# A graph network's message stage: 20 messages split beside the weighted adjacency, in a ring that TensorE addresses by register; ScalarE makes every eighth weighted onehot; the counts stay in SBUF

## The edit

- ScalarE makes the weighted onehots of tiles 7, 15, 23, ... (4 activations each); VectorE makes the other 70. The ring has 8 tiles instead of 12, and TensorE's loop takes two groups a turn instead of three, with no remainder behind the loop.
- The first 20 messages are split in the stage of the weighted adjacency: ScalarE's high halves from tile 16 on, VectorE's low halves from tile 24 on, three for each 8 tiles.
- The split messages lie in one ring of 20 tiles. TensorE's loop over the message groups takes two groups a turn instead of four, and reads which half of the ring to use into a register; the address of the moving operand is worked out from it.
- The gathers have 40 buffers, five of them in the place of the normalized nodes, and each gather from the 41st on waits for the low half 40 tiles before. The counts stay in SBUF. GpSimd gathers one tile of rows of the input before the table is ready.
- TensorE waits for VectorE's copy of the weighted adjacency only behind the message groups. The last layer's weights are loaded in two parts behind the last message group, no longer in one behind the last low half, and the late parameter rows ahead of them.

```diff
-MRING = 4 * MT
+MUN = 2
+MRING = 2 * MUN * MT
+WACT = 8
 ARING = 2 * CT_
-WUN = 3
+WUN = 2
 WRING = WUN * GT
 EARLY = 3
 
...
-        GR = 40
         GG = 5
-        gath = [a1(D * j if j < 8 else 10880 + D * (j - 8), D, T) for j in range(GR)]
...
-        hilo = [A1[0:T, at_ + D * j:at_ + D * j + D].bitcast(F16).rearrange("p (k n) -> p k n", k=2)
-                for at_, n in ((3378, 14), (2048, 4), (19072, 2)) for j in range(n)]
...
+        gath = [a1(at_ + D * j, D, T) for at_, n in ((0, 8), (2208, 13), (16000, 14), (A1_WORDS, NT)) for j in range(n)]
+        GR = len(gath)
+        HILO_AT = 10880
+        hilo = [A1[0:T, HILO_AT + D * j:HILO_AT + D * j + D].bitcast(F16).rearrange("p (k n) -> p k n", k=2)
+                for j in range(MRING)]
+        fetched_row = a1(15232, D, T)
+        hilos = A1[0:T, HILO_AT:HILO_AT + D * MRING].bitcast(F16)
...
-        wohs = [A1[0:T, at_ + NP * j:at_ + NP * j + NP].bitcast(F16).rearrange("p (k n) -> p k n", k=2)
-                for at_, n in ((3378 + 5 * NP, 6), (2048, 1), (3378, 5)) for j in range(n)]
...
+        wohs = [A1[0:T, at_:at_ + NP].bitcast(F16).rearrange("p (k n) -> p k n", k=2)
+                for at_ in [5872 + NP * (j + 1) for j in range(WRING - 1)] + [5872]]
...
-            sp.wait_ge(S("CT_act"), 2)
-            for lo, hi in SPLIT:
-                sp.dma_start(counts[lo:hi], CTf[lo:hi]).then_inc(S("CT_moved"), 16)
-
...
-            sp.wait_ge(S("lo_ready"), GR + EXTRA)
-            sp.wait_ge(S("CT_moved"), 32)
-            for lo, hi in SPLIT:
-                sp.dma_start(CTf[lo:hi], counts[lo:hi]).then_inc(S("CT_moved"), 16)
-
-            sp.wait_ge(S("lo_ready"), ET)
-            sp.dma_start(w3, w3_in).then_inc(S("w3_in"), 16)
+            sp.wait_ge(S("lo_ready"), ET - GG)
             sp.dma_start(rows_late, rows_in[EARLY:NROW].partition_broadcast(128)).then_inc(S("rows_late_in"), 16)
+            sp.wait_ge(S("split_free"), ET)
+            sp.dma_start(w3[:, 0:C * D], w3_in[:, 0:C * D]).then_inc(S("gat_in"), 16)
+            sp.dma_start(w3[:, C * D:W3COLS], w3_in[:, C * D:W3COLS]).then_inc(S("w3_in"), 16)
             sp.wait_ge(S("hn_ready"), 3)
...
+            pool.indirect_dma_start(fetched_row, None, x_in, bass.IndirectOffsetOnAxis(edgei[:, 0, 0:1], 0)
+                                    ).then_inc(S("row_fetched"), 16)
+            pool.wait_ge(S("row_fetched"), 16)
             pool.wait_ge(S("table_ready"), 1)
 
             for t in range(ET):
-                if t in range(GR, GR + EXTRA, GG):
-                    pool.wait_ge(S(f"gathered{(t - GR) // GG}"), 16 * GG)
-                if t == GR + NT:
-                    pool.wait_ge(S("CT_moved"), 32)
-                if t >= GR + EXTRA:
+                if t >= GR:
+                    if t % GG == 0:
+                        pool.wait_ge(S(f"gathered{t % GR // GG}"), 16 * GG)
                     pool.wait_ge(S("lo_ready"), t - GR + 1)
-                pool.indirect_dma_start(gath_of(t // GR, t % GR), None, table.rearrange("r n f -> (r n) f"),
+                pool.indirect_dma_start(gath[t % GR], None, table.rearrange("r n f -> (r n) f"),
                                         bass.IndirectOffsetOnAxis(idx[:, t:t + 1], 0)
                                         ).then_inc(S(f"gathered{t % GR // GG}"), 16)
...
+            def high_message(t):
+
+                if t % GG == 0:
+                    act.wait_ge(S(f"gathered{t % GR // GG}"), 16 * GG * (t // GR + 1))
+                if t >= MRING:
+                    act.wait_ge(S("split_free"), t - MRING + 1)
+                act.activation(hilo[t % MRING][:, 0], gath[t % GR], ACT.Copy, scale=edgew[:, 1, t:t + 1]
+                               ).then_inc(S("hi_ready"), 1)
+
+            def equal_sources(t):
+
+                if t == WACT - 1:
+                    act.wait_ge(S("y_stored0"), 32 * R // 2)
+                    act.wait_ge(S("y_stored1"), 32 * R // 2)
+                else:
+                    act.wait_ge(S("wonehots_act"), t // WACT)
+                link(act.activation(equal, iota[0:T, :], ACT.Abs, scale=-1.0, bias=edgef[:, 0, t:t + 1]))
+                link(act.activation(equal, equal, ACT.Relu, scale=-1.0, bias=1.0))
+
+            def weighted_onehot(t):
+
+                act.wait_ge(S("wohs_used"), t + 1)
+                for k in range(2):
+                    last = act.activation(wohs[t % WRING][:, k], equal, ACT.Copy, scale=wsplit[:, k, t:t + 1])
+                last.then_inc(S("wonehots_act"), 1)
+
+            for i in range(ET // WACT):
+                equal_sources(WACT * i + WACT - 1)
+                if i >= 2:
+                    for t in range(3 * (i - 2), min(3 * (i - 1), MRING)):
+                        high_message(t)
+                weighted_onehot(WACT * i + WACT - 1)
             act.wait_ge(S("adjacency_done"), 2)
             act.activation(squares(AwTf, 0, 12), adjacency(0, 12), ACT.Copy).then_inc(S("AwT_act"), 1)
...
-            act.wait_ge(S("edgew_in"), 16)
-            with act.Fori(0, ET // GR) as i:
-                for j in range(GR):
-                    t = i * GR + j
-                    if j % GG == 0:
-                        act.wait_ge(S(f"gathered{j // GG}"), 16 * GG * (i + 1))
-                    act.wait_ge(S("split_free"), t + 1)
-                    act.activation(hilo[j % MRING][:, 0], gath_of(i, j), ACT.Copy, scale=edgew[:, 1, ds(t, 1)]
-                                   ).then_inc(S("hi_ready"), 1)
+            for t in range(MRING, ET):
+                high_message(t)
...
-            act.wait_ge(S("w3_in"), 16)
+            act.wait_ge(S("gat_in"), 16)
...
-            def weighted_groups(i, count):
-
-                for u in range(count):
-                    pe.wait_ge(S("wonehots"), GT * (i * WUN + u + 1))
+            with pe.Fori(0, GROUPS // WUN) as i:
+                for u in range(WUN):
+                    pe.wait_ge(S("wonehots"), i * (WACT - 1) + GT * (u + 1) - u)
+                    if u == WUN - 1:
+                        pe.wait_ge(S("wonehots_act"), i + 1)
                     add_edges(1, i, u, [[wohs[GT * u + j][:, k] for k in range(2)] for j in range(GT)], un=WUN)
                     close(0).then_inc(S("wohs_used"), GT)
...
-            pe.wait_ge(S("AwT_dve"), 1)
-
             clear(range(3))
             pe.wait_ge(S("reached_ready"), 2)
-            pe.sem_inc(S("split_free"), MRING)
-            with pe.Fori(0, MGROUPS // UN) as i:
-                for u in range(UN):
-                    pe.wait_ge(S("hi_ready"), MT * (i * UN + u + 1))
-                    pe.wait_ge(S("lo_ready"), MT * (i * UN + u + 1))
+            with pe.Fori(0, MGROUPS // MUN) as i:
+                half = pe.value_load(halves[0:1, ds(i, 1)], min_val=0, max_val=1)
+                for u in range(MUN):
+                    pe.wait_ge(S("hi_ready"), MT * (i * MUN + u + 1))
+                    pe.wait_ge(S("lo_ready"), MT * (i * MUN + u + 1))
 
                     def add(d):
                         for j in range(MT * u, MT * (u + 1)):
                             for k in range(2):
-                                mm(PS[0:T, d * D:d * D + D], ohd[:, ds(i * (UN * MT * NP) + (j * NP + d * T), T)],
-                                   hilo[j % MRING][:, k], start=False, stop=False, skip_group_check=True)
+                                mm(PS[0:T, d * D:d * D + D], ohd[:, ds(i * (MUN * MT * NP) + (j * NP + d * T), T)],
+                                   hilos[:, ds(half * (MUN * MT * 2 * D) + (2 * j + k) * D, D)], start=False, stop=False, skip_group_check=True)
 
                     for_reached(2, i, u, add)
                     close(0).then_inc(S("split_free"), MT)
...
+            pe.wait_ge(S("AwT_dve"), 1)
...
-            pe.wait_ge(S("w3_in"), 16)
...
+            pe.wait_ge(S("w3_in"), 16)
...
-            pack(2, bits, MGROUPS, UN)
+            pack(2, bits, MGROUPS, MUN)
+            dve.memset(halves[:, 0:MGROUPS // MUN:2], 0)
+            link(dve.memset(halves[:, 1:MGROUPS // MUN:2], 1))
...
-                for j in range(count):
-                    t = i * WRING + j
-                    dve.wait_ge(S("wohs_used"), t + 1)
-                    if j == 7:
-                        dve.wait_ge(S("y_stored0"), 32 * R // 2)
-                        dve.wait_ge(S("y_stored1"), 32 * R // 2)
-                    for k in range(2):
-                        last = dve.tensor_scalar(wohs[j][:, k], iota[0:T, :], edgef[:, 0, ds(t, 1)],
-                                                 wsplit[:, k, ds(t, 1)], ALU.is_equal, ALU.mult)
-                    last.then_inc(S("wonehots"), 1)
-
-            with dve.Fori(0, ET // WRING) as i:
-                weighted_onehots(i, WRING)
-            weighted_onehots(ET // WRING, ET % WRING)
+            def weighted_onehot(t):
+
+                dve.wait_ge(S("wohs_used"), t + 1)
+                for k in range(2):
```

(98 more changed lines are left out.)

## The computation

```python
h = jnp.maximum(_layernorm(x, axis=-1), 0.0)
x = x + _L1_gnn_ref(h, edge_weight1, weight, gate_weight, src, dst, rel_type)
#   all_msg = einsum('nf,rfo->rno', h, weight); msg = all_msg[rel_type, src] * norm * gate
#   agg = segment_sum(msg, dst, num_segments=n_nodes); relu(agg)
h = jnp.maximum(_layernorm(x, axis=-1), 0.0)
x = x + _L2_gnn_ref(h, edge_weight, Wp, bp, W1, b1, W2, b2, src, dst)
#   hp = relu(h @ Wp.T + bp) ** 2
#   agg = segment_sum(edge_vals[:, None] * hp[src], dst, num_segments=N) ** 0.5
```

## Baseline

| what | us |
|---|---|
| median of 3 runs (lowest, highest) | 624.82 (624.38, 626.02) |
| the profiled execution: its time, its span | 621.6, 619.8 |
| busy in the span: TensorE, VectorE, ScalarE, GpSimd | 462.3, 433.2, 237.0, 168.0 |
| gathers (L448): 80, mean of one; idle before them | 1.33; 140.5 |
| weighted onehots (L1511): 160, median of one, first and last start | 0.435; 221.6, 303.6 |
| register operations of L1016's weight loads: 100, median of one | 0.046 |
| VectorE's copy of the weighted adjacency (L1519), start, duration | 315.47, 1.85 |
| first gather, last gather (start) | 226.18, 363.39 |
| last group of L1016 (start, duration) | 372.41, 2.39 |

### Profiler output for the unedited kernel

How to read it: one execution, slowest core, us unless ns; L and a number is a source line. 1 busy time by engine, 2 the same in 40 slices (tenths; PEclk the granted TensorE clock), 3 DMA queues, 4 the chain that set the end, 5 groups by cost and what they waited for, 6 DMA issues and landing times.

```text
span 619.8 us, 11005 instructions
## 1 busy us (share of the span) xinstructions
PE 462.3 (75%) x3779; PEld 363.5 (59%) x3780; DVE 433.2 (70%) x865; ACT 237.0 (38%) x358; POOL 168.0 (27%) x128
## 2 busy tenths in 40 slices
PE   1688788995799967776657657949898588679781
PEld 0488675665799957776636544526543344348551
DVE  7575776333555485978458447968899999995866
ACT  5445551410344310000058442227973556743421
POOL 0000000200000038888848840000000178871200
PEclk9988979999599998999968967969979598999986
DMA  6000002003278733333322655000000000000001
GB/s 186 2 2 0 1 1 69 1 1 115 71 229 276 247 100 87 83 84 84 84 86 54 161 101 241 1 1 1 1 1 0 1 1 0 0 1 2 0 1 41
DMA packets 18435, 37.47 MB, mean 60 GB/s; under 512 B 8885, under 2 KB 10929, under 8 KB 17633
## 3 DMA queue, kind: packets, MB, share of 16 engines
q1 hardware_dynamic: 8155, 26.58, 13.3%
q0 software_dynamic: 10240, 10.33, 6.9%
HBM read 24.38 MB, written 12.44 MB: 59 GB/s over the span
## 4 chain that ended last, share of the span: by engine, by line
PE 49%; DVE 25%; issue 12%; ACT 8%; DMA 3%; POOL 1%; DVEq 1%; ACTq 0%; SPq 0%; PEld 0%; POOLq 0%; PEldq 0%
PE PS L878 16%; PE PS L975 9%; PE PS L808 6%; PE PS L919 5%; DVE A L1682 3%; DMA A<-table,idx 2%; PE PS L1016 2%; DVE A L1619 2%; PE PS L818 2%; PE PS L1140 2%; DVE A L1511 2%; ACT A L650 2%; DVE PS L1675 2%; PE PS L799 2%; PE PS L1180 1%
## 5 line engine op out<-in xcount | busy, mean ns | idle before, releaser
L448 POOL DMA_INDIRECT A<-table,idx x80 | 106.4, 1330 | 140.5 <-issue 128.6
L878 PE MATMUL PS<-A 125*125 (+1 forms) x1520 | 111.4, 237 | 33.6 <-issue 21.4
L878 PEld LDWEIGHTS PS<-A 125*125 125x125 f16 x1520 | 107.5, 150 | 37.5 <-issue 37.5
L478 POOL TENSOR_TENSOR A<-A 128x625 f32<-128x625 f32 x31 | 39.7, 1292 | 140.6 <-ACT A L752 123.7
L1511 DVE TENSOR_SCALAR A<-iota,edgef,A 125x626 f16<-125x626 f16 x160 | 63.7, 471 | 19.2 <-PE PS L865 18.7
L808 PE MATMUL PS<-A 128*125 128x256 f16 (+1 forms) x350 | 49.9, 299 | 9.1 <-ACT A L769 3.5
L975 PE MATMUL PS<-A 128*125 128x256 f16 x480 | 54.4, 276 | 2.1 <-DVE A L1466 2.1
L975 PEld LDWEIGHTS PS<-A 128*125 128x125 f16 x480 | 54.2, 138 | 2.2 <-issue 2.2
L808 PEld LDWEIGHTS PS<-A 128*125 128x125 f16 (+1 forms) x350 | 43.8, 148 | 13.3 <-DVE A L1453 3.9
L1016 PE MATMUL PS<-A 125*125 125x256 f16 x200 | 34.5, 341 | 18.9 <-issue 8.4
L1140 PE MATMUL PS<-A,ident 128*128 128x512 f32 (+3 forms) x136 | 45.6, 464 | 2.9 <-ACT A L723 1.6
(11 more groups left out here) (273 smaller groups left out, 780.8 us busy)
## 6 DMA issues: line engine op xcount, KB each, us to landing
table<-A SPq DMA_DIRECT2D x16, 560.0 KB
A<-in_w SPq DMA_DIRECT2D x16, 256.0 KB, 4.0
A<-in_w SPq DMA_DIRECT2D x1, 2560.0 KB, 9.0
A<-in_w SPq DMA_DIRECT2D x1, 1536.0 KB, 8.5
counts<-A SPq DMA_DIRECT2D x1, 1367.2 KB
A<-counts SPq DMA_DIRECT2D x1, 1367.2 KB
A<-table,idx POOLq DMA_INDIRECT x80, 3.9
A<-in_rows SPq DMA_DIRECT2D x1, 1280.0 KB, 11.9
```

Source lines behind the costliest of these rows:

```text
L448: pool.indirect_dma_start(gath_of(t // GR, t % GR), None, table.rearrange("r n f -> (r n) f"), bass.IndirectOffsetOnAxis(idx[:, t:t + 1], ...
L478: pool.tensor_tensor(hc[:, c], hss[n % 2][:, c], Cs[:, n % 2], ALU.mult).then_inc(S("hc_ready"), 1)
L878: mm(PS[0:T, at_:at_ + T], src_[:, s * T:s * T + T], onehot, start=False, stop=False, skip_group_check=True)
```

## A guess before measuring

TensorE was taken to lead the adjacency and, with its issue gaps, to bound the message stage. Starting 5.5 us earlier, that stage would end near 368 us, 7 us earlier, with later stages moving along: 617.5 us, range 609 to 626.

## Measured

The edit cost 2.6% of the run time.

| | median us | lowest, highest | ratio to before, 95% interval |
|---|---|---|---|
| before | 624.60 | 623.71, 626.02 | |
| changed | 642.29 | 639.15, 642.75 | 1.0262 (1.0223 to 1.0301) |

The change makes the kernel 17.7 us slower; forecast were 617.5 us and a range of 609 to 626.

What follows compares the result with a forecast made beforehand.

Steps and rivals of the forecast that it cites:

- two register loads every second group and a register operation per matmul add perhaps 2 us: Message stage on TensorE: the new register instructions were to add perhaps 2 us, moving its end from near 366 to near 368 us.
- The prediction's way to be slower: Register addresses bare in TensorE's queue 9 us, dearer loop turn 3 to 5 us, short ring 3 us: about 631 us; chance 0.18.
- almost half of the 3.1 us per group were gaps of issue: Message stage before the change: 13 groups took 321.6 to 362 us, 3.1 us each, almost half of it issue gaps.
- The start of the message stage: First message group on TensorE: forecast 5.5 us earlier, from -2.5 us in the weighted adjacency and about -3 us of waits.
- The wait between the adjacency and the first message group: Before the first message group: no more waiting for VectorE's copy (1.85 us) or the first splits (2.71 us), about -3 us.
- The term of -2.5 us for the weighted adjacency: Weighted adjacency: loop remainder gone, about -4.5 us; ten turns instead of six and a shorter ring give back about 2 us.
- The gathers did as forecast: GpSimd's gathers: no 8.28 us stall; the last could start near 348 us instead of 363.39 us, its group ending near 359 us.
- 366 us before its additions: End of the message stage: sixteen groups from 316 us at the old pace of 3.1 us each, before the new register instructions.

## Review

### Why the prediction was wrong

The main cause of the slower kernel is the register address of the matmuls' moving operand. With the same loop, the half still loaded, but a fixed tile as moving operand (which leaves out the sum of the messages and no wait) the kernel took 624.40 us instead of 642.29 us: 17.9 us for 200 matmuls, 0.09 us each. Without the load of the ring's half as well it took 618.07 us: another 6.3 us. With four groups a turn and fixed addresses it took 613.28 us: the loop's four additional turns are the last 4.8 us, or 3.1 us by the stages in the traces. Together these are 29.0 us; the rest of the change is worth -11 to -12 us (613.28 us against 624.60 to 625.54 us before). With four groups a turn and the register address kept, the kernel that does read the messages took 635.85 us, 22.6 us more than with fixed addresses, so it is the address and not the place of the fixed tile.

The failed step is the term "two register loads every second group and a register operation per matmul add perhaps 2 us". The register operations and the load of the half alone measured 24.2 us (17.9 + 6.3), and the additional turns, whose load of the word is the second of those register loads, 3 to 5 us more. The prediction's way to be slower named these parts at 9 us for 200 operations and 3 to 5 us for the turns, and ended at 631 us; it was the right mechanism at half its size. Two errors made it small.

- The operations were priced at their own duration of 46 ns. The trace of the changed kernel counts 218 register operations at the message matmuls where before there were 100, so 118 more, and 17.9 us divided by 118 is 0.15 us each. In a group of ten matmuls the sequencer reached the branches 1.6 us after its first register operation with the register address, and 0.8 us after it without. The Trainium skill (Perfetto Trace Analysis, Sequencer-only Instruction) says that for such an operation the profile shows the execution alone, and that fetching and decoding it lie ahead of its start. The trace agrees in so far as the ten operations of such a group start about 0.16 us apart (321.3 to 322.7 us) and are shown with 0.046 us; the issue of the matmuls lies between them too, and how the 0.15 us divide, no run shows.
- They were taken to be hidden behind the array. But the sequencer, with its tests of five bits and its register operations a group, set the pace of most of the stage before the change already. The prediction had the sign of it: almost half of the 3.1 us per group were gaps of issue. Two measurements bear it out. Without the register address, groups of one square started 2.60 us apart with bursts of 2.39 us at half clock and 2.59 us apart with bursts of 1.30 us at full clock, so the array was not the limit. And from its first to its thirteenth message group the kernel before took 37.3 us (321.62 to 358.95), and the changed kernel with fixed addresses and four groups a turn, whose first 20 messages were split ahead, 37.0 us (317.86 to 354.83), so to have them ready gained nothing there:

```profile
317.86 2.14 PE L1026 MATMUL PS<-A 125*125 125x256 f16 x10 [0.31 <-issue]
...
354.83 3.74 PE L1026 MATMUL PS<-A 125*125 125x256 f16 x20 [2.11 <-DVE A L1523]
...
363.45 1.30 PE L1026 MATMUL PS<-A 125*125 125x256 f16 x10 [1.25 <-issue]
```

The start of the message stage was forecast 5.5 us earlier and came 6.1 us earlier in the one trace of the changed kernel, but in part by luck. The wait between the adjacency and the first message group, forecast 3 us shorter, is 3.55 us and was 6.15 us; in the five kernels that share this part of the change it was 2.6 to 3.5 us. That term was right. The term of -2.5 us for the weighted adjacency was not: it took 89.4 us (222.57 to 311.98) where it took 90.0 us (225.42 to 315.47), and 89.4 to 93.1 us in the five others. The loop's remainder with its gap of 3.32 us is gone, and yet the stage as a whole is not shorter; what took its gain, no run separates. The other 2.9 us of the 6.1 us are an earlier start of the adjacency, which the prediction did not have; in the five others it started between 223.2 and 226.6 us.

The gathers did as forecast: the last one started at 350.34 us against a forecast of near 348 us, and 363.39 us before. They bound nothing afterwards, because TensorE was behind. What they are worth shows with fixed addresses and four groups a turn: from the thirteenth group to the start of the last, that kernel took 8.6 us (354.83 to 363.45), and the kernel before, whose last gathers came late, 13.5 us (358.95 to 372.41). Its stage took 46.9 us, 2.9 us a group, and ended at 364.75 us where the prediction had 366 us before its additions. Of the pace of the old instructions, then, the reading was right; it was the new instructions that were not costed.

The low clock was not a cause. The granted clock was 0.50 to 0.84 of full speed in the stage, two levels of 1.2 and 2.4 GHz mixed, and TensorE was busy 8.7 us longer with the same matmuls (43.2 us against 34.5 us). It was full from 312 to 315.5 us and fell when the bursts of the first groups, 1.61 us long, stood 3.7 us apart. With four idle matmuls behind each group the clock was 0.79 to 0.99 from 325 us on, and the kernel took 642.02 us. Nor did TensorE wait for the splits: the profile put 16.6 us of its idle time down to VectorE's low halves, and with fixed addresses and four groups a turn, the splits untouched, 29.0 us went.

### What to carry to other kernels

In a loop of short matmul groups with branches and register addresses, reckon the sequencer's time first: find the distance between two groups whose data is ready, and compare it at both clocks. If it is the same, the array does not set the pace, and control instructions that are added there come out in full. Here a register operation cost about three times its shown duration, 0.15 us against 0.046 us. A ring addressed by a register costs an operation per matmul; unrolling the loop over the whole ring makes the addresses fixed and saves turns as well. And where a wait is put down to an engine that had long been done, look at the waiting engine's own control instructions.

A term that matches in one trace is not yet confirmed: in the six traces of kernels with the same instructions up to there, the weighted adjacency ended between 311.98 and 319.72 us.

### What the runs showed of the hardware that was not expected

- A register address for the moving operand costs 0.09 us per matmul of 256 columns where the sequencer sets the pace (17.9 us for 200), though the operation itself is shown with 0.046 us.
- Loading a value into a register of TensorE, with its range assertion, takes 0.7 us in the trace and 0.8 us by the kernel's time (6.3 us for eight; 0.30 us of it shown as the load). A turn of the loop with its load of a word takes 0.8 us by the stages in the traces and 1.2 us by the kernels' times (3.1 and 4.8 us for four).
- Without a register address, groups of ten matmuls started 2.59 us apart at full clock and 2.60 us at half clock, with bursts of 1.30 and 2.39 us: the sequencer hid the clock altogether.
